# Layer-norm statistics on ScalarE's accumulator, loads issued one by one, one gather and some taps moved to other states

### What is the reference?

```python
# layer 0 (per image: 192 channels, 48 x 48 tokens; 384 inner channels, 16 states)
xin, z = split(x_hwc @ in_proj_w.T)
u = silu(depthwise_conv3x3(xin) + conv_b)
dt_low, Bp, Cp = split(u @ x_proj_w.T)
delta = softplus(dt_low @ dt_proj_w.T + dt_proj_b)
h_t = exp(delta_t * A) * h_(t-1) + delta_t * u_t * B_t      # for each of 16 states
y_t = sum_states(h_t * C_t) + u_t * D_param
mu, var = y.mean(-1), y.var(-1)                              # over the 384 inner channels
out = ((y - mu) * rsqrt(var + 1e-5) * ln_g + ln_b) * silu(z)
fused = conv1x1(out @ out_proj_w.T); x = x + instance_norm(fused)
# layer 1: layer norm, 4x4 windows times a sedenion weight (16 x 192 square), gelu, projection, MLP
```

### What was edited?

The mean of y comes from the accumulator of ScalarE's copies out of PSUM, now three of 384 columns; the variance from three squares of y minus its mean, on ScalarE in slot 4. GpSimd makes variance plus epsilon, the power and the shift; VectorE has no part in it any more. The four loads of layer 1's weights, all in slot 6 of the fifth step before, are issued in slots 8 and 12 of the fifth step and slots 1 and 5 of the sixth. The gather of u D moves from slot 2 to slot 8, and the taps of the third channel group from 1, 4, 4 to 3, 4, 2 in slots 2, 3, 4.

```diff
--- before.py
+++ after.py
@@ -185,8 +185,8 @@
 
         dtw, pick = yt[:, 0], yt[:, 1, 0:2 * ST]
         alog, cw = (yt[:, 2, at:at + ND * k].rearrange("p (m k) -> p m k", m=ND) for at, k in ((0, ST), (ND * ST, 9)))
-        st6, mv = sb("st6", [P, ND, 6]), sb("mv", [P, ND, 2])
-        rstd = sb("rstd", [P, 3, ND])
+        sums = sb("sums", [P, 3, ND])
+        rstd = sb("rstd", [P, 4, ND])
         og = sb("og", [P, ND, TC])
 
         opw_a, opw_b = og[:, 0], og[0:HALF, 1]
@@ -240,7 +240,7 @@
         decayed = count("decayed", [(f"{s % ST}.{m}", "S" if s < ST else "A", 1) for s in range(AHEAD, ST + AHEAD) for m in range(ND)])
         scanned = count("scanned", [(f"{s}.{m}", "S", 1) for s in range(ST) for m in range(ND)])
         scaled = count("scaled", [(f"{s}", "S", 1) for s in range(ST)])
-        turned = [(f"{s}", "O", 1) for s in range(ST - 2, ST)] + [(s, "S", 1) for s in ["ud", *map(str, range(ST - 2))]]
+        turned = [(f"{s}", "O", 1) for s in range(ST - 2, ST)] + [(s, "S", 1) for s in [*map(str, range(6)), "ud", *map(str, range(6, ST - 2))]]
         gathered, nine = count("gathered", turned), count("nine", turned)
 
         pooled = count("pooled", [(f"{ST - 1}", "O", 1)] + [(f"{s}", "S", 1) for s in range(ST - 1)])
@@ -257,8 +257,7 @@
         exp_set, ln_set = count("exp_set", [("x", "A", 1)]), count("ln_set", [("x", "U", 1)])
         delta_set, du_set, ud_set = count("delta_set", [("x", "U", 1)]), count("du_set", [("x", "A", 1)]), count("ud_set", [("x", "A", 1)])
         yt_set = count("yt_set", [(f"{j}", "O", 1) for j in range(ND)])
-        stat_set = count("stat_set", [(f"{j}", "O", 1) for j in range(ND)])
-        mv_set = count("mv_set", [("x", "O", 1)])
+        mean_set, spread_set = count("mean_set", [("x", "O", 1)]), count("spread_set", [("x", "O", 1)])
         veps_set, rstd_set = count("veps_set", [("x", "O", 1)]), count("rstd_set", [("x", "O", 1)])
         shift_set = count("shift_set", [("x", "O", 1)])
         normed = count("normed", [(f"{j}", "O", 1) for j in range(ND)])
@@ -327,6 +326,7 @@
         vec = shared.vec
         small = [(sgn, d["sgn"]), (shared.b1, d["b1"]), (vec[:, :, 0:1], d["vec"][:, 0:P].rearrange("v (p o) -> p v o", o=1)),
                  (vec[0:HALF, :, 1:2], d["vec"][:, P:CH].rearrange("v (p o) -> p v o", o=1))]
+        NEXT_AT = [(NS - 2, 8), (NS - 2, 12), (NS - 1, 1), (NS - 1, 5)]
         next_loads = [(wmm, d["wmm"]), (wkt, d["wkt"]), (wmt[:, :, 0:2], d["wmt"]), (wtt[:, :, 0:2], d["wtt"])]
 
         def load(eng, what, done):
@@ -497,19 +497,20 @@
             def block(src, b, s):
 
                 return nc.tensor.matmul(gather_flat[:, bass.ts(b, P)], src[:, b % ND, bass.ts(b // ND, P)], ident[:], is_transpose=True,
-                                        start=(s == "ud" and b in (0, 4, 8)), stop=(s == ST - 1 and b in (3, 7, 8)))
+                                        start=(s == 0 and b in (0, 4, 8)), stop=(s == ST - 1 and b in (3, 7, 8)))
 
             def gather_up(n, s, at):
 
 
                 src = ud if s == "ud" else prod[:, slot(n, s)]
-                if s == "ud":
-                    pe.wait_ge(ud_set.sem, ud_set.after(n.shift(-1), "x"))
+                if s == 0:
                     if on("O", n):
                         pe.wait_ge(yt_set.sem, yt_set.after(n, f"{ND - 1}"))
                     else:
                         pe.wait_ge(mergedone, ND)
                         pe.wait_ge(xin_set.sem, xin_set.after(n.shift(-1), "2"))
+                if s == "ud":
+                    pe.wait_ge(ud_set.sem, ud_set.after(n.shift(-1), "x"))
                 else:
                     pe.wait_ge(scaled.sem, scaled.after(n, f"{s}"))
                     pe.wait_ge(pooled.sem, pooled.after(n.shift(1) if s == ST - 1 else n, f"{s}"))
@@ -527,7 +528,7 @@
                 last.then_inc(gathered.sem, 1)
 
             CONV1, CONV0 = (0, 13, CONV), (0, 15, 21, CONV)
-            WHOLE1, WHOLE2 = (0, 4, 8, 9), (0, 1, 5, 9)
+            WHOLE1, WHOLE2 = (0, 4, 8, 9), (0, 3, 7, 9)
 
             def emit(n, par):
                 X, A, S, O = on("X", n), on("A", n), on("S", n), on("O", n)
@@ -536,7 +537,7 @@
                         spread_c(n, s, par)
                     if O and s < 2:
                         gather_up(n.shift(-1), ST - 2 + s, (n, s))
-                    if S and s == 2:
+                    if S and s == 8:
                         gather_up(n, "ud", (n, s))
                     if S and s >= 2:
                         gather_up(n, s - 2, (n, s))
@@ -611,8 +612,20 @@
                         act.wait_ge(filled.sem, filled.after(n.shift(-1), "back2"))
                 if i == 2 and on("S", n):
                     act.wait_ge(scanned.sem, scanned.after(n, "2.1"))
-                part = slice(i * BANK, min((i + 1) * BANK, ND * TC))
-                nc.scalar.activation(yt_flat[:, part], gather_flat[:, part], ACT.Copy).then_inc(yt_set.sem, 1)
+                part = bass.ts(i, DI)
+                nc.scalar.activation(yt_flat[:, part], gather_flat[:, part], ACT.Copy, accum_out=sums[:, 0, i:i + 1]).then_inc(yt_set.sem, 1)
+
+            def spreads(n):
+
+
+                act.wait_ge(yt_set.sem, yt_set.after(n, f"{ND - 1}"))
+                nc.scalar.activation(sums[:, 1, :], sums[:, 0, :], ACT.Copy, scale=-1.0 / DI).then_inc(mean_set.sem, 1)
+                act.wait_ge(mean_set.sem, mean_set.after(n, "x"))
+                if more(n, 1):
+                    act.wait_ge(filled.sem, filled.after(n.shift(-1), "out1"))
+                for j in range(ND):
+                    last = nc.scalar.activation(og[:, j, :], yt[:, j, :], ACT.Square, bias=sums[:, 1, j:j + 1], accum_out=sums[:, 2, j:j + 1])
+                last.then_inc(spread_set.sem, 1)
 
             def take_xin(n, m):
 
@@ -624,7 +637,7 @@
 
                 act.wait_ge(shift_set.sem, shift_set.after(n, "x"))
                 for j in range(ND):
-                    nc.scalar.activation(yt[:, j, :], yt[:, j, :], ACT.Identity, bias=rstd[:, 2, j:j + 1],
+                    nc.scalar.activation(yt[:, j, :], yt[:, j, :], ACT.Identity, bias=rstd[:, 3, j:j + 1],
                                          scale=rstd[:, 1, j:j + 1]).then_inc(normed.sem, 1)
 
             def take_conv(n, m):
@@ -741,8 +754,11 @@
                         silu_of_first(n, m)
                 if s == 5:
                     silus(n)
-                if n.off == NS - 2 and s == 6:
-                    load(act, next_loads, next_in)
+                if n.off >= NS - 2 and (n.off, s) in NEXT_AT:
+                    i = NEXT_AT.index((n.off, s))
+                    load(act, next_loads[i:i + 1], next_in)
+                if O and s == 4:
+                    spreads(n)
                 if S and s == 6:
                     take_z(n, 0)
                 if A and s == 7:
@@ -863,9 +879,13 @@
 
             def deviations(n):
 
+                pool.wait_ge(spread_set.sem, spread_set.after(n, "x"))
+                nc.gpsimd.tensor_scalar(rstd[:, 0, :], sums[:, 2, :], 1.0 / DI, EPS, ALU.mult, ALU.add).then_inc(veps_set.sem, 1)
                 pool.wait_ge(veps_set.sem, veps_set.after(n, "x"))
                 pool.wait_ge(half_set, 1)
                 nc.gpsimd.tensor_tensor(rstd[:, 1, :], rstd[:, 0, :], mhalf[:], ALU.pow).then_inc(rstd_set.sem, 1)
+                pool.wait_ge(rstd_set.sem, rstd_set.after(n, "x"))
+                nc.gpsimd.tensor_tensor(rstd[:, 3, :], rstd[:, 1, :], sums[:, 1, :], ALU.mult).then_inc(shift_set.sem, 1)
 
             def scale_third(n, s):
 
@@ -1082,22 +1102,8 @@
                     if n.off == NS and s == 6:
                         dve.wait_ge(fz_set.sem, fz_set.after(n, "1"))
                         fused_statistics(fn_a, P, 0)
-                    if O and s == 6:
-
-                        dve.wait_ge(yt_set.sem, yt_set.after(n, f"{ND - 1}"))
-                        for j in range(ND):
-                            nc.vector.bn_stats(st6[:, j, :], yt[:, j, :]).then_inc(stat_set.sem, 1)
-                        dve.wait_ge(stat_set.sem, stat_set.after(n, f"{ND - 1}"))
-                        for j in range(ND):
-                            last = nc.vector.bn_aggr(mv[:, j, :], st6[:, j, :])
-                        last.then_inc(mv_set.sem, 1)
-                        dve.wait_ge(mv_set.sem, mv_set.after(n, "x"))
-                        nc.vector.tensor_scalar(rstd[:, 0, :], mv[:, :, 1], EPS, None, ALU.add).then_inc(veps_set.sem, 1)
                     if S:
                         scan(n, s, ND - 1)
-                    if O and s == 7:
-                        dve.wait_ge(rstd_set.sem, rstd_set.after(n, "x"))
-                        nc.vector.scalar_tensor_tensor(rstd[:, 2, :], mv[:, :, 0], -1.0, rstd[:, 1, :], ALU.mult, ALU.mult).then_inc(shift_set.sem, 1)
                     if n.off == NS and s == 8:
                         finish(n)
                     if n.off == -1 and s == 12:
```

### What does the profiler show before the change?

The page is one execution under the profiler, slowest core; times in us unless marked ns, Lnnn a source line. Parts: engine busy times, 40 slices in busy tenths (PEclk is TensorE's granted clock), DMA queues, the critical chain, the costliest instruction groups (busy, mean ns, idle before and its releaser), DMA issues. The chain is left out here.

```text
span 737.2 us, 10568 instructions; the slowest of 8 cores (731.4 to 737.2 us)
## 1 busy us (share of the span) xinstructions
PE 637.9 (87%) x3759; PEld 514.7 (70%) x3759; DVE 524.4 (71%) x834; ACT 388.5 (53%) x759; POOL 411.2 (56%) x275
## 2 busy tenths in 40 slices
PE   8997688789788977994675569799999999999998
PEld 5674475557556744772465456589999999999997
DVE  6797998999999999996899996585244233232434
ACT  2756766776786669654855764354223124132143
POOL 3299898789888988996699883473000000000000
PEclk9998999799899999998767688879999999999999
DMA  8346444345433434357423310400000000000000
GB/s 175 57 130 112 95 102 110 73 88 93 99 90 76 109 95 94 85 110 177 136 82 112 97 33 1 96 1 2 1 13 9 5 13 1 14 13 1 14 1 25
DMA packets 38692, 48.65 MB, mean 66 GB/s; under 512 B 7152, under 2 KB 37872, under 8 KB 38384
## 3 DMA queue, kind: packets, MB, share of 16 engines
q1 hardware_dynamic: 35520, 44.36, 26.3%
q10 hardware_dynamic: 3120, 3.62, 1.8%
HBM read 45.90 MB, written 2.06 MB: 65 GB/s over the span
## 5 line engine op out<-in xcount | busy, mean ns | idle before, releaser
L904 POOL TENSOR_TENSOR drive<-du,brow 128x1152 f32<-128x1152 f32 x95 | 252.3, 2656 | 8.7 <-DVE du L1016 8.7
L1005 DVE TENSOR_TENSOR_SCAN hst<-far,carry,drive 128x384 f32<-128x384 f32 x160 | 155.3, 1001 | 13.1 <-ACT far L715 13.0
L499 PE MATMUL gather<-ident,prod 128*128 128x128 f32 x864 | 126.2, 298 | 29.7 <-ACT gather L715 29.3
L715 ACT ACTIVATE far<-delta,aneg 128x384 f32<-128x384 f32 x192 | 110.7, 583 | 65.4 <-DVE hst L1005 56.3
L499 PEld LDWEIGHTS gather<-ident,prod 128*128 128x128 f32 x864 | 112.4, 155 | 41.4 <-issue 36.0
L1404 PE MATMUL wps<-xm,weights 128*128 128x144 f32 x768 | 129.3, 291 | 1.0 <-POOL tpm L1332 1.0
L879 POOL TENSOR_TENSOR prod<-hst,crow 128x384 f32<-128x384 f32 x96 | 98.5, 1026 | 52.0 <-DVE hst L1005 34.9
L1308 POOL TENSOR_SCALAR trs<-tmv 96x3 f32<-96x3 f32 x16 | 4.3, 266 | 205.9 <-DVE tmv L1618 205.3
L1404 PEld LDWEIGHTS wps<-xm,weights 128*128 128x128 f32 x768 | 108.1, 192 | 3.8 <-POOL tpm L1332 1.7
L494 PE MATMUL cps<-low,pick_r 128*128 128x384 f32 x96 | 53.0, 552 | 52.4 <-DVE prod L995 52.4
L995 DVE TENSOR_TENSOR prod<-hst,cps 128x768 f32<-128x768 f32 x96 | 89.0, 927 | 5.0 <-issue 3.4
(11 more groups left out here) (223 smaller groups left out, 1170.3 us busy)
## 6 DMA issues: line engine op xcount, KB each, us to landing
brow<-rows_dram SPq DMA_DIRECT2D x96, 192.0 KB, 3.2
crow<-crows_dram SPq DMA_DIRECT2D x96, 192.0 KB, 3.4
out_dram<-x_a SPq DMA_DIRECT2D x8, 144.0 KB, 1.8
weights<-wmm_dram ACTq DMA_DIRECT2D x1, 1024.0 KB, 9.5
weights<-wkt_dram ACTq DMA_DIRECT2D x1, 1024.0 KB, 14.3
x_a<-x_dram SPq DMA_DIRECT2D x1, 936.0 KB, 8.7
out_dram<-x_b SPq DMA_DIRECT2D x8, 72.0 KB, 2.0
weights<-wmt_dram ACTq DMA_DIRECT2D x1, 512.0 KB, 15.7
```

What stands on the lines that cost most here:

```text
L499: return nc.tensor.matmul(gather_flat[:, bass.ts(b, P)], src[:, b % ND, bass.ts(b // ND, P)], ident[:], is_transpose=True, start=(s == "ud ...
L715: nc.scalar.activation(decay[m], delta[:, par, m, :], ACT.Exp, scale=aneg[:, m, s:s + 1]).then_inc(decayed.sem, 1)
L904: nc.gpsimd.tensor_tensor(drive[:, t % RING], du[:], brow[:, t % RING, :].unsqueeze(1).broadcast_to([P, ND, TC]), ALU.mult).then_inc(drive ...
L1005: nc.vector.tensor_tensor_scan(hst[:, s % RING, m, :], decay[m], drive[:, s % RING, m, :], carry[:, s, m:m + 1] if n.off else 0.0, ALU.mul ...
```

### What were the times without the change?

| what | value |
|---|---|
| time, median of 3 | 739.15 us (737.85 to 739.17) |
| the profiled execution's own time | 739.0 us |
| its span, slowest core (all cores 731.4 to 737.2) | 737.2 us |
| PE / DVE / ACT / POOL busy | 87% / 71% / 53% / 56% |
| scan, 128x384 (DVE L1005) | about 1.0 us each |
| decay, 128x384 (ACT L715) | 0.583 us each |
| drive, 128x1152 (POOL L904) | 2.656 us each |
| third product, 128x384 (POOL L879) | 1.026 us each |
| DVE busy in 264 to 333 us / in 333 to 403 us | 65.07 of 69 / 57.30 of 70 us |
| POOL busy in 264 to 333 us | 61.31 of 69 us |

### What happened to the run time?

New time over old: 0.9836, so faster.

The changed kernel takes 726.84 us (median of four; 725.92 to 727.29) against 739.14 us: 12.3 us less, a ratio of 0.9836 with a 95% interval of 0.9819 to 0.9853. In some executions of any of these kernels the cores of one die are granted a lower clock and take some per cent longer; all times given here are medians of the executions without that.

What follows compares the result with a forecast made beforehand. A long chain through layers 0 and 1 bounds the kernel, VectorE nearly always busy in layer 0; 6.5 + 5 + 6.5 - 1.5 = 16.5 us, counted as 15, gives 724 us, between 717 and 732.

Steps and rivals of the forecast that it cites:

- taken off for GpSimd: Whole kernel: GpSimd, almost as full as VectorE, gets two more small operations, so the sum of 16.5 us counts as 15.
- faster: Outcome that the changed kernel takes less time than before: chance 0.93, against same 0.03 and slower 0.04.
- Loads: Fifth tile: issued one by one, the four loads do not queue; 7.5 us back, less about 1 us, 6.5 us.
- Gather of u D: State 3 of ordinary tiles: VectorE's 1.12 us wait goes, TensorE has room in state 8; about 5 us over five tiles.
- Statistics, and silus that start earlier: Five tiles: statistics mostly hidden by the silus; earlier silu and 1.02 us shift return 1.3 us each, 6.5 us.
- Taps moved to other states: Second tile's last chunk of taps is shorter, so silu starts earlier: about 0.5 us a tile.
- After the last tile: Nothing hides ScalarE there: its three squares stand ahead of silu, 1.5 us lost.
- The way to the other side: Squares delay decays and silus 2.5 us in six tiles, loads return under 8 us, clock stays low: 743 us; slower 0.04.

### Why was the prediction right, and where a term of it was not?

The forecast was 724 us (717 to 732) with 15 us off; measured are 726.84 us and 12.3 us off. The main cause is the term that it named first and largest: the four weight loads, issued together, held ScalarE's instruction queue in the fifth tile, the decays came late, and the scans waited. With the loads spread and nothing else changed, the old kernel went from 738.67 to 729.74 us, and with them together again the new one went from 726.84 to 734.3. That the sum came so near is in part luck: of a term of 6.5 us (statistics off VectorE, earlier silus) 2.3 us came, and after the last tile 2.9 us were lost and not 1.5; the loads gave 1 to 2 us more than forecast, and 1.5 us had been taken off for GpSimd without a wait to show for it, which made up for part of that. The chance of 0.93 for "faster" was too high if a change under 2% counts as the same: it is clear of noise, but 1.6%.

The terms, one by one:

- **Loads.** Forecast: 7.5 us back (the waits of 4.40 and 3.14 us), less 1 us for new issues between the decays, 6.5 us in all. Measured: 8.9 us alone, 7.5 to 8.3 us within the change. The mechanism is right. In the fifth tile, where the forecast looked, the slowest core gains 7.3 us: the later wait of VectorE for the logarithm (1.2 us, now 0.4) also went, and the issues in their new places cost nothing that the scans show. The other 2.3 us of the slowest core lie behind the last scans and in layer 1, where no load is open. There TensorE's granted clock was 0.50 in the first 4 us before the change (core 7) and 0.85 with the loads spread (core 2); the forecast had no term for that.
- **Gather of u D.** Forecast: 1.12 us in each of five tiles, about 5 us. Putting it back in slot 2, with the rest as changed, cost 4.0 us. State 3 does give about 1 us a tile, and part of it is lost again in state 8, where VectorE waits 2.05 us for a gather that stands behind the x projection (0.99 us with the gather of u D back in slot 2). Before that run I expected almost all to be given back, 0 to 1.5 us; that was wrong.
- **Statistics, and silus that start earlier.** Forecast: 1.3 us in each of five tiles, 6.5 us (its two parts, 0.5 and 1.02 us, in fact make 1.5). This is the mis-sized term. With the statistics back on VectorE the kernel takes 726.5 us, no different: the scans end 2.3 us later, and the loss after the last tile is gone. In the tiles with two silus VectorE waits anyway until ScalarE is through them and their table loads, and this wait covers the statistics, as the prediction said; but I then added the 1.02 us of the shift and 0.5 us of an earlier silu as if nothing stood behind them. With statistics and shift on VectorE it waits 0.57 and 0.81 us in the fourth tile, without them 2.74 and 2.05. The silus do end 0.55 us earlier, as the scan of state 7 shows, but TensorE's chain of gather, x projection and gather then ends last, and in the third and fourth tiles 0.24 and 0.71 us are given back by state 8. Only the sixth tile, with one silu and no x projection, pays: 3.1 us.
- **Taps moved to other states.** Forecast: the 0.5 us of the earlier silu. They were not tried alone, but the gain has a price that the forecast left out. From state 3 to state 6 the scans of the third to fifth tiles lose 0.49 us, and in state 7 they win 0.56. Both stay when the gather of u D is put back and when the statistics are, and neither is there when the loads alone are spread. That leaves the taps, with next to nothing in sum.
- **After the last tile.** Forecast: 1.5 us lost. Measured between the kernels with and without VectorE's statistics: 2.9 us (22.95 and 25.8). 1.3 us of it is the chain that I had named: squares, table load, silu, normalisation in one row on ScalarE. The other part I had not counted: on seven of the eight cores the clock fell during the last output matmuls, to a mean of 0.70 instead of 1.00 on core 2, and twelve of them took 5.60 instead of 3.97 us.
- **The way to the other side.** The squares were feared to delay decays and silus by 2.5 us a tile. From state 2 to state 7 the scans of the second to fifth tiles keep their distance within 0.05 us whether ScalarE makes the squares or not.

The measured parts, each taken out of the changed kernel, are 7.5 for the loads, 4.0 for the gather and -0.4 us for the statistics with the end of layer 0: 11.1 us (13.0 by the ratios to before), against 12.3. Each part is uncertain by 1 to 2 us, so nothing can be read from what is left over.

In TensorE's chain the clock plays a part. From the first gather after the silus to the next gather the fourth tile takes 5.10 us before, 5.97 after, and 4.91 with the gather of u D back in slot 2, for the same matmuls. The last two stretches in windows (us; busy and count of PE, PEld, DVE, ACT, POOL; granted clock; DMA share; GB/s), first the changed kernel's core 7:

```profile
265.60:268.60 3.00, 2.97 (x11) 2.26 (x12) 3.00 (x4) 1.94 (x4) 2.84 (x5) 0.50 0.25 78
268.60:271.60 3.00, 3.00 (x8) 0.99 (x6) 1.33 (x2) 0.17 (x1) 3.00 (x3) 0.63 0.09 25
```

and the kernel with the gather of u D back in slot 2, also core 7:

```profile
264.50:267.50 3.00, 2.92 (x11) 2.21 (x12) 3.00 (x4) 1.98 (x4) 2.84 (x5) 0.50 0.15 48
267.50:269.50 2.00, 2.00 (x8) 0.78 (x7) 1.37 (x2) 0.18 (x1) 2.00 (x2) 0.96 0.13 26
```

In both, TensorE had stood idle 3.46 us behind the silus, and the granted clock is 0.50 (1.2 GHz); it is back at 1.00 (2.4 GHz) for nearly all of the next stretch with the gather in slot 2 (0.96), and for a part of it only in the changed kernel (0.63). Where the gather of u D stands in TensorE's order is the only thing that differs; why it shifts the clock's return was not tried.

The metric is the slowest core, and the hold was not the same on all. In the profile before, the two held entries add up to 10.5 us on core 7 (span 737.2) and 10.4 on core 3 (735.9), but to 5.3 us on core 1 (731.5). The hold is not the whole of it: on cores 0 and 5 it was 9.9 and 10.8 us and yet they ended at 733.0 and 733.9; they are the two cores without the low clock behind the last scans. Spread, the loads also bring the cores together: 723.6 to 727.6 us with them alone. The median core won 8.9 us (732.4 to 723.5) where the slowest won 11.8.

On the two silus: the Trainium skill, "ScalarE: Activation LUTs", section "What ACT_TABLE_LOAD costs", gives about 1.28 us for a table load and another 1.38 us of drain. The trace agrees with the load (1.28 us) and shows no such gap on either side of it: before the change in the sixth tile the decay ahead ends at 405.51, the load starts at 405.53 and the silu at 406.83.

### What carries over to other kernels?

Read the DMA-issuing entries of a compute engine's queue for their duration: one that lasts microseconds instead of half a one is a stall of that engine, even if the transfer itself is not urgent. Work that VectorE did here inside a wait for another engine was free; moving it away changed the name of the wait and little else. So price such a move tile by tile, with what ends last behind the wait that it lay in, and price the first and last tiles on their own. If the kernel's time is that of the slowest core, look at how a stall differs from core to core before sizing it from one of them, and look at the granted clock in later stretches that the change does not touch.

### What did the runs show of the hardware?

- An issue of a weight load on ScalarE's queue took 0.36 to 0.68 us where it was not held. With all four issued together, one of them, the fourth or in the opposite order the third, took 2.0 to 6.4 us, differing from core to core. With 2,048 pieces of 512 B open, those of the new load included, there was no hold; with 2,176 and 2,304 (128 rows of 8 KB count as 128) there was one on every core; and with 1,280, two loads of 8 KB rows ahead, there was one of up to 2.3 us on some cores and none on others. Bytes do not order these cases, and the count alone does not either. SyncE's queue was not held: in the profile before its four issues between 336 and 352 us took 0.32 us each. Two pairs, or the many-piece loads first, lost 0 and 2.8 us where the many-piece loads last lost 7.5. The Trainium skill, "DMA: Bandwidth & Descriptors", section "Issuing engines are not separate DMA queues", says that the time on the sequencer to initiate a DMA is usually small relative to the DMA itself: the unheld issues agree (0.36 us for a load that lands after 6.6 us), the held one does not (5.55 us, landing after 17.3).
- A sum taken with ScalarE's accumulator adds an instruction that reads it, here in the changed kernel by the tile `yt` (ns: minimum, median, maximum; then the first and last start in us):

```profile
L616 ACT ACTIVATE yt<-gather x18: 472/487/492, 108.0 to 441.6; 128x384 f32<-128x384 f32 x18
L616 ACT ACTIVATION_READ_ACCUMULATOR yt<-gather x18: 193/202/208, 108.4 to 442.0; 128x1 f32 x18
L627 ACT ACTIVATE og<-yt,sums x18: 598/603/617, 116.7 to 443.7; 128x384 f32<-128x384 f32 x18
L627 ACT ACTIVATION_READ_ACCUMULATOR og<-yt,sums x18: 185/187/191, 117.2 to 444.2; 128x1 f32 x18
```

Starts of consecutive squares are 0.60 to 0.62 us apart, about the length of one. Consecutive decays of the same size, which have no such read, are 0.58 us long and start 0.51 us apart at the closest. So the read costs about 0.1 us a pass.
